# Attention, expert and shared feed-forward on one core: the second pair's projections woven between the first maxima, and the last token chain's second half spread over other steps

## The chip, the cores and the metric

The kernel runs on 1 core of one Trainium2 chip. The metric is the device time of one execution in microseconds. Five engines work beside each other, each through its own instructions in order: TensorE (PE in the profile, its weight loads PEld), VectorE (DVE), ScalarE (ACT), GpSimd (POOL) and SyncE, which issues DMAs (SPq is its DMA queue). They wait for one another by semaphores.

## The reference, cut to what matters

The input is 4 batches of 1024 tokens with 128 columns.

```python
x = x + layernorm(attention(layernorm(x)))     # 8 heads, width 64, softmax with a position bias
x = x + layernorm(ffn(layernorm(x)))
# ffn: shared = silu(x @ sg) * (x @ su) @ sd     (128 -> 1024 -> 128), every token
#      routed = 8 experts, 2 per token, at most 640 tokens each, chosen by a router;
#      silu(xg @ rg) * (xg @ ru) @ rd, weighted and added to the token's row
```

## The kernel before, in words

The attention runs in 8 groups (batch by half of the heads, 4 heads each). A group has 32 units: two heads' scores of a key block against half of the queries, each unit 4 score matmuls, an exponential on ACT, and later the product with the values. Between the units stands side work from a list with hand-made places (`at_unit(u, p)`): row maxima of the scores for the next group (a matmul into a side bank and a reduction on DVE, `max`), projections (`qk`: three matmuls on PE, a copy and two half copies on ACT, the low half on DVE), the value projection (`v`), and the token chain of a finished batch.

**The setup.** The list `FIRST` (L171) has no units beside it: the transposes of the normalised input (`ln1`), the first pair's four projections (`QK[0]`), `v`, the second pair's four projections (`QK[1]`), the 32 maxima of the first half, their transpose (`rows`), and the four projections of the next group. PE (L1417 to L1431) and DVE (L1903 to L1909) go through it in order. ACT (L1105 to L1116) does so too, but returns at once for a maximum; before the first maximum it copies the router's weights, casts the windows of the bias that the maxima add (`max_windows(0)`, tile devM), spreads constants for heads 2 and 3 into Q (`spread_constants`), and does `late_constants` (L1092): indicators, two casts, four more spreads, and six scalings of the shared weights. The maxima of heads 2 and 3 read the second pair's projections and the spread constants of those heads (L1316, L1319). Up to item 42 six PSUM banks are used in turn, afterwards three. On SP's queue stand in order: eight copies between Q and K tiles (`cross`, L637), which wait for all eight projections; five zero fills of the gather buffer, 528 KB each (L675); and `max_rows` (L652): the row maxima to DRAM and back into Q, after which the first scores may start.

**The last token chain.** The last batch's tokens go through it in two halves of 512: transpose of the attention's output and division (`otr`), transpose (`aT`), output projection (`y`), layer norm (`last_ln` "y": statistics; "x1": standardise, add to the input, statistics; "xf": standardise into xf, statistics), transpose (`xT`, two copies on ACT, a low half on DVE), router (`lg`, then `choose_last` on DVE), and positions (`pos`, then `assign_last`, which ends in the slots of the tokens). The reciprocal root between two of the steps is `power` on POOL (L772). The first half stands in the last attention group at the places `LAST_AT` (L204). The second half stands in the shared feed-forward of batch 0 at the steps `END_AT` (L2103), given as (batch, step).

The shared feed-forward (`shared`, L1471 on PE, L1133 on ACT, L1927 on DVE) has 16 steps to a batch. A step on PE is six matmuls of 512 columns into one of two buffers each of psS0 and psS1; ACT takes the silu of the first; DVE multiplies (L1934); ACT rounds the product (`hidden_hi`) and DVE takes its low half (`hidden_lo`, L1925). Step k+2 on PE waits for silu and product of step k. Steps 2 to 7 and 10 to 15 of a batch can also hold a sixth of a down projection (`down`, L1451), 15 or 18 matmuls of 128 columns; in batch 0 only steps 10 to 15 do. Hooks run at the end of a step on each engine.

POOL issues the scatters of the tokens to the experts' buffer: `scatter_last(h, k)` (L864) marks the rows and starts four indirect DMAs. It stands in one order with the `power` calls (L931 to L940). Afterwards SP loads the rows (`load_rows`, L721), once all are in the buffer, and PE transposes them (`rows_T`, L1512) after batch 1 of the shared part.

Of the kernel before, what the change touches and what calls it, by code (L numbers as in the profile page):

```python
# [141 lines left out]
def side_list(carried, kept, tokens, next_qk=4, more=()):  # L142
# [15 lines left out]
    for k, uses in split.items():  # L158
# [9 lines left out]
N_HALF = len(maxima(0, 1))  # L168


FIRST = [(0, *use) for use in [("ln1", 0, h) for h in range(NH)] + QK[0] + [("v",)] + QK[1] + maxima(0, 0)  # L171
         + [("mxp", 0, 0), ("rows", 0, 0)] + QK[0]]
N_FIRST = len([use for use in FIRST if use[1] not in HOOKS])
FIRST_NEXT = N_FIRST - len(QK[0])
# [8 lines left out]
def group_0():  # L183
# [4 lines left out]
    for b, k in ((1, 1), (2, 15), (3, 28)):  # L188
        for at, uses in ln1_at(b, k):
# [10 lines left out]
SIDE_0 = paced(group_0())  # L200
SIDE_1 = paced(side_list(CARRY_1, N_HALF - CARRY_EVEN, {5: [OTR[0]], 6: [OTR[1]]}))
SIDE_EVEN, SIDE_ODD = paced(LIST_EVEN), paced(LIST_ODD)
LAST_TOKENS = {0: [("xT", 0), ("xT", 1)], 4: [("lg",)], 5: [OTR[0]], 6: [OTR[1]], 8: [("pos",)]}
LAST_AT = ((18, 1, ("last", "otr", 0)), (19, 1, ("last", "aT", 0)), (20, 2, ("last", "y", 0)), (20, 2, ("last_ln", "y", 0)),  # L204
           (21, 2, ("last_ln", "x1", 0)), (22, 2, ("last_ln", "xf", 0)), (28, 1, ("last", "xT", 0)), (30, 1, ("last", "lg", 0)))
SIDE_7 = paced(woven(maxima(1, 1)[N_HALF - CARRY_ODD:], LAST_TOKENS) + [("mxp", 1, 1), ("rows", 1, 1)], cost_of(LIST_ODD)) + [
    (at_unit(u, p), *use) for u, p, use in LAST_AT]
assert [use[0] for use in SIDE_7] == sorted(use[0] for use in SIDE_7)
# [126 lines left out]
def sandwich_kernel(nc, x, W_qk, W_v, W_out, b_out, conv, router_w, rg, ru, rd, sg, su, sd, out):  # L335
    with ExitStack() as ctx:
# [75 lines left out]
        msq = sb("msq", [P, T])  # L412
        vare = sb("vare", [P, T])
        rstd = sb("rstd", [P, T])
        lg = sb("lg", [P, T, E])
        mx8 = sb("mx8", [P, T, E])
        ix8 = sb("ix8", [P, T, E], U32)
# [124 lines left out]
        s_scat = sem("rows_scattered")  # L542
        s_xfree = sem("rows_tile_free")
        s_tok = sem("vector_token_chain")
        s_last = sem("vector_last_token_chain")
        s_sig = sem("softmax_ready")
        s_wts = sem("weights_ready")
# [212 lines left out]
        def _(pool):  # L760
# [71 lines left out]
            for k in range(3):  # L832
                pool.wait_ge(s_swh, k + 1)
                pl.tensor_tensor(sw_lo[:, k, :], sw_st[:, k, :], sw_hi[:, k, :], ALU.subtract).then_inc(s_swl, 1)
            for e in range(E):
                pl.memset(iota8[:, e:e + 1], float(e)).then_inc(s_late, 1)
            pl.memset(cum[:].rearrange("p t e -> p (t e)"), 0.0).then_inc(s_late, 1)
# [37 lines left out]
                        in_=xfw[:, t, :], in_offset=None, bounds_check=SLOTS - 1,  # L875
                        oob_is_err=False).then_inc(s_scat, 16)

            def scatter(b):
                power(B + 3 * b + 2)
                pool.wait_ge(s_xf, b + 1)  # L880
                pool.wait_ge(s_slot, b + 1)
                hold(pool, s_ppass)
                for k in range(2):
                    own = dstf[:, k, bass.ds(b * T, T)]
                    pl.tensor_tensor(xfw[:, :, D], own, ones32[:, 0:T], ALU.mult).then_inc(s_mark, 1)
                    pool.wait_ge(s_mark, 2 * b + k + 1)
                    hold(pool, s_ppass)
                    for t in range(T):
                        pl.indirect_dma_start(  # L889
                            out=xg_dram, out_offset=bass.IndirectOffsetOnAxis(ap=slot[:, t, k:k + 1], axis=0),  # L890
                            in_=xfw[:, t, :], in_offset=None, bounds_check=SLOTS - 1,
                            oob_is_err=False).then_inc(s_scat, 16)
                    if k == 0:
                        pool.wait_ge(s_scat, SCAT * b + SCAT // 2)
                        hold(pool, s_ppass)
                pool.wait_ge(s_scat, SCAT * (b + 1))
                pool.sem_inc(s_xfree, 1)

            def standardise(src, dst, at):

# [25 lines left out]
            with pool.Fori(0, B - 2) as i:  # L926
# [1 line left out]
                clear_max(2 * i + 4, at_odd, SIDE_ODD, 0)  # L928
                scatter(i)
                first(at_even, SIDE_EVEN, i + 1)  # L930
            scatter(B - 2)  # L931
            for k in range(3):
                power(B + 3 * (B - 1) + k, slice(0, TH))
            scatter_last(0, 0)
            for k in range(2):
                power(B + 3 * B + k, slice(TH, T))
            scatter_last(0, 1)
            power(B + 3 * B + 2, slice(TH, T))
            for k in range(2):
                scatter_last(1, k)  # L940
# [58 lines left out]
        def _(act):  # L999
# [104 lines left out]

            for _, i, use in indexed(FIRST):  # L1105
                if i is None:
                    continue
                if use[0] == "v":
                    spread_constants((0, 1))
                if use == maxima(0, 0)[0]:  # L1110
                    act.wait_ge(s_rwT, 1)
                    copy(rwT[:], psO[:, 0:E]).then_inc(s_rwTc, 1)
                    max_windows(0)
                    spread_constants((2, 3))
                    late_constants()
                side_use(AT_FIRST, i, use, (1, 0, 1) if i >= FIRST_NEXT else (0, 0, 0), None)  # L1116
# [30 lines left out]
            def store_sums(b, hf):  # L1147
                act.wait_ge(s_dn, 2 * b + hf + 1)
                scaled(shf[:, b * N + hf * HALF:b * N + (hf + 1) * HALF],
                       psO[:, hf * HALF:(hf + 1) * HALF], 1.0 / (WSCALE * HSCALE)).then_inc(s_shc, 1)  # L1150

            end_hooks = [{}, {}]
            for i, use in enumerate(END):
                b, k = END_AT[use[2:]]
                end_hooks[b].setdefault(k, []).append(lambda i=i, use=use: side_use(AT_END, i, use[1:], None, B - 1))
# [417 lines left out]
        def _(dve):  # L1573
# [181 lines left out]
            def last_ln(at, schedule, stage, h):  # L1755
# [3 lines left out]
                if stage == "y":  # L1759
                    i, = where(schedule, "last", "y", h)  # L1760
                    dve.wait_ge(m_free[at.bank(i)], at.count(i))
                    statistics(clast, lambda t: ysb[:, t, :], "variance", LN_EPS, False, ts)
                elif stage == "x1":
                    dve.wait_ge(s_rstd, k + 1)
                    for t in range(ts.start, ts.stop):
                        clast.mark(v.tensor_scalar(ysb[:, t, :], ysb[:, t, :], mv[:, t, 0:1], rstd[:, t:t + 1],
                                                ALU.subtract, ALU.mult))
                    clast.wait()
                    dve.wait_ge(s_xs, 16 * (B + 1) + 16 * b)
                    v.tensor_tensor(x1[:, b * T + ts.start:b * T + ts.stop, :], xs[:, ts, :], ysb[:, ts, :],  # L1770
                                    ALU.add).then_inc(s_x1, 1)
                    dve.wait_ge(s_x1, b + h + 1)
                    statistics(clast, lambda t: x1[:, b * T + t, :], "variance", LN_EPS, False, ts)
                else:
                    dve.wait_ge(s_rstd, k + 2)
                    dve.wait_ge(s_xfree, B)
                    for t in range(ts.start, ts.stop):
                        last = v.tensor_scalar(xf[:, t, :], x1[:, b * T + t, :], mv[:, t, 0:1], rstd[:, t:t + 1],
                                               ALU.subtract, ALU.mult)
                        if t < ts.stop - 1:  # L1780
                            clast.mark(last)
                    last.then_inc(s_xf, 1)
                    dve.wait_ge(s_xf, b + h + 1)
                    statistics(clast, lambda t: xf[:, t, :], "square", RMS_EPS, False, ts)

# [314 lines left out]
TOK_B = 1 + 2 * T + 1 + 2  # L2100
TOK_STEPS = TOK_A + TOK_B + T + 1 + 2 + 1 + 3 + 2

END_AT = {("pos", 0): (0, 1), ("otr", 1): (0, 1), ("aT", 1): (0, 2), ("y", 1): (0, 4), ("ln", "y"): (0, 4), ("ln", "x1"): (0, 6),  # L2103
          ("ln", "xf"): (0, 8), ("xT", 1): (0, 9), ("lg", 1): (0, 11), ("pos", 1): (0, 13)}

# [1 line left out]
_INS = ['L0_attn_x', 'L0_attn_W_qk', 'L0_attn_W_v', 'L0_attn_W_out', 'L0_attn_b_out', 'L0_attn_conv',  # L2107
# [22 lines left out]
```

## Time and profile before

| what | us |
|---|---|
| runs | 938.76, 937.86, 937.05 |
| median | 937.86 |
| the profiled execution's own time | 937.76 |
| its span, first to last instruction | 936.0 |
| PE busy | 840.2 (90%) |
| DVE busy | 678.5 (72%) |
| ACT busy | 591.9 (63%) |
| POOL busy | 271.2 (29%) |

Times in the rows count from the start of the span. In a timeline a row is an instruction, or a merged run of equal ones, with its start, its length, and in brackets the idle time of the engine before it and what ended that. Neighbours on an engine overlap a little, so the distance from one start to the next is what an instruction costs in a row of them. The clock column of a table by stretches is the granted clock of TensorE as a share of 2.4 GHz: 1.00 is that level, 0.50 the lower one of 1.2 GHz, and a value between is a mix of both.

### The profile page before, as it was taken

To read this page: it belongs to the slowest core of one execution; us is meant where nothing else is said; L and a number is where in the kernel's file an instruction comes from. 1 tells how busy PE (TensorE), PEld (TensorE's weight loads), DVE (VectorE), ACT (ScalarE), POOL (GpSimd) and SP (SyncE) were. 2 spreads that over 40 slices of the span, in tenths; PEclk is the share of its full clock that TensorE was granted. 3 is DMA by queue.
4 is the path that set the end of the run, shared out by engine and by line. 5 is a ranking of instruction groups with operands and counts; after the bars stand their busy time and mean duration, and the time that the engine had idled before them with its cause. 6 is when DMAs were issued, how large, how long until landed. Compare 5 with 4: busy or idle time off the path is not lost.

```text
span 936.0 us, 17655 instructions
## 1 busy us (share of the span) xinstructions
PE 840.2 (90%) x6275; PEld 417.3 (45%) x6275; DVE 678.5 (72%) x1624; ACT 591.9 (63%) x866; POOL 271.2 (29%) x276
## 2 busy tenths in 40 slices
PE   4469799999999999999899999999879999998773
PEld 2124244335434434534343443444446677764433
DVE  7678776676687677588578758762577778876994
ACT  6976447856765775684676667546545677767651
POOL 7130241001322043150215133025233024444773
PEclk9789999999999999999999999999989999999997
DMA  6420740040040041013004004000201123304311
GB/s 183 111 96 1 190 129 23 2 91 2 1 113 1 2 99 39 2 32 82 4 7 117 1 2 112 3 5 13 70 5 34 51 79 116 106 29 119 99 35 35
DMA packets 55051, 52.38 MB, mean 56 GB/s; under 512 B 5833, under 2 KB 41552, under 8 KB 54970
## 3 DMA queue, kind: packets, MB, share of 16 engines
q1 hardware_dynamic: 51642, 46.59, 18.6%
q0 software_dynamic: 3328, 4.73, 1.6%
q8 instruction: 49, 0.80, 0.4%
q14 instruction: 32, 0.26, 0.1%
HBM read 20.72 MB, written 16.02 MB: 39 GB/s over the span
## 4 chain that ended last, share of the span: by engine, by line
PE 67%; DVE 15%; ACT 6%; issue 5%; DMA 2%; POOL 2%; SPq 1%; DVEq 0%; ACTq 0%; POOLq 0%
PE psX L1370 12%; PE psX L1321 11%; PE psS L1396 10%; PE psS L1397 10%; DVE mxh L1711 3%; PE psS L1447 3%; DVE probs L1925 3%; PE psS L1448 2%; PE psS L1449 2%; PE psS L1399 2%; PE psX L1447 2%; PE psX L1449 2%; PE psX L1448 2%; DVE V L1934 2%; PE psX L1324 1%
## 5 line engine op out<-in xcount | busy, mean ns | idle before, releaser
L1711 DVE TENSOR_REDUCE mxh<-psX 128x1 f32<-128x512 f32 x496 | 325.0, 687 | 109.6 <-PE psX L1324 68.4
L1057 ACT ACTIVATE probs<-psS 128x1024 f32<-128x1024 f32 x256 | 260.1, 1024 | 179.6 <-PE psS L1399 130.7
L1396 PE MATMUL psS<-Q,K 128*128 128x512 f16 x512 | 194.2, 379 | 3.2 <-issue 2.3
L1397 PE MATMUL psS<-Q,K 128*128 128x512 f16 x512 | 194.1, 379 | 0.0
L1321 PE MATMUL psX<-K,Q 128*128 128x512 f16 x496 | 180.7, 385 | 10.9 <-DVE mxh L1711 6.9
L1370 PE MATMUL psX<-probs,V 128*32 128x512 f32 x1024 | 137.2, 608 | 0.1
L1321 PEld LDWEIGHTS psX<-K,Q 128*128 128x128 f16 x496 | 46.3, 98 | 118.4 <-issue 63.2
L1399 PEld LDWEIGHTS psS<-devS,both_of 128*128 128x128 f16 x576 | 56.0, 97 | 68.3
L775 POOL TENSOR_TENSOR rstd<-vare,mhalf 128x4 f32<-128x4 f32 (+1 forms) x27 | 36.0, 1335 | 165.2 <-DVE vare L1594 153.5
L1396 PEld LDWEIGHTS psS<-Q,K 128*128 128x128 f16 x512 | 50.3, 98 | 60.7 <-ACT probs L1057 14.1
L860 POOL MEMSET Q<- 1x2048 f16 x12 | 21.6, 1798 | 183.8 <-PE psX L1292 183.5
L1399 PE MATMUL psS<-devS,both_of 128*128 128x84 f16 (+2 forms) x576 | 71.3, 197 | 0.0
L947 POOL DMA_INDIRECT y_dram<-K,dst_of x40 | 41.0, 1025 | 91.7 <-ACT K L1004 81.9
L1447 PE MATMUL psS<-xT,sw_hi 128*128 128x512 f16 x128 | 50.5, 395 | 18.5 <-DVE V L1934 14.2
L1324 PE MATMUL psX<-devM,flip 128*128 128x148 f16 x308 | 66.0, 214 | 0.0
L1934 DVE SCALAR_TENSOR_TENSOR V<-V,psS 128x512 f32<-128x512 f32 x64 | 43.6, 685 | 27.9 <-PE psS L1449 14.8
L1397 PEld LDWEIGHTS psS<-Q,K 128*128 128x128 f16 x512 | 49.9, 97 | 23.4
L1001 ACT ACTIVATE probs<-V 128x512 f16<-128x512 f32 x64 | 40.1, 626 | 26.9 <-DVE V L1934 26.6
L1139 ACT ACTIVATE V<-psS 128x512 f32<-128x512 f32 x64 | 37.5, 590 | 23.8 <-PE psS L1449 23.6
L889 POOL DMA_INDIRECT xg_dram<-xfw,slot x48 | 47.1, 982 | 18.3 <-issue 13.8
L1001 ACT ACTIVATE pair_hi<-psX 128x512 f16<-128x512 f32 x59 | 35.2, 596 | 27.2 <-PE psX L1292 27.0
L1925 DVE TENSOR_TENSOR probs<-V,probs 128x512 f16<-128x512 f32 x64 | 51.2, 801 | 0.6
(255 smaller groups left out, 1617.4 us busy)
## 6 DMA issues: line engine op xcount, KB each, us to landing
xs<-in_L_attn_x_dram SPq DMA_DIRECT2D x8, 512.0 KB, 5.0
Q<-Q SPq DMA_DIRECT2D x16, 256.0 KB, 4.1
K<-K SPq DMA_DIRECT2D x16, 256.0 KB, 4.5
Q<-QL SPq DMA_DIRECT2D x16, 256.0 KB, 4.8
K<-KL SPq DMA_DIRECT2D x16, 256.0 KB, 5.1
y_dram<-xfw SPq DMA_DIRECT2D x8, 512.0 KB, 6.3
xg_dram<-xfw SPq DMA_DIRECT2D x5, 528.0 KB, 5.6
K<-xg_dram SPq DMA_DIRECT2D x8, 330.0 KB, 3.0
```

Source lines behind the costliest of these rows:

```text
L1001: return nc.scalar.activation(dst, src, ACT.Copy)
L1057: nc.scalar.activation(probs[:, u % 8, :], psS[u % 2][:], ACT.Exp, scale=SCALE).then_inc(s_exp, 1)
L1321: last = mm(dst, Q1[:, hd, qt * P:(qt + 1) * P], K1[:, hd, h * HALF:(h + 1) * HALF], start=True, stop=not pieces)
L1324: last = mm(dst[:, a:z], flip[:], devM[:, hd, c:c + z - a], start=False, stop=True)
L1370: last = mm(psO[32 * g:32 * g + 32, 0:HALF], V[:, hg, t, g, :], probs[:, slot, (g % 2) * HALF:(g % 2 + 1) * HALF], start=(t == 0), stop=(t ...
L1396: mm(o, K1[:, hd, kt], Q1[:, hd, cols], start=True, stop=False)
L1397: last = mm(o, K2[:, hd, kt], Q2[:, hd, cols], start=False, stop=not pieces)
L1399: last = mm(o[:, x:z], both_of[of][:], devS[:, hd, c:c + z - x], start=False, stop=j == len(pieces) - 1)
L1447: mm(o, l_hi, r_hi, start=start, stop=False)
L1711: v.tensor_reduce(mxh[:, a, g * TH + qt % TH, h:h + 1], src, AX_X, ALU.max).then_inc(free, 1)
L1925: v.tensor_tensor(hS[:, hf, c, 1, :], ut[:, kk % 2, :], hS[:, hf, c, 0, :], ALU.subtract).then_inc(s_h, 1)
L1934: v.scalar_tensor_tensor(ut[:, k % 2, :], th[:, k % 2, :], HSCALE / WSCALE, psS[1][:, (k % 2) * HALF:(k % 2 + 1) * HALF], ALU.mult, ALU.mu ...
```

## The change

In `FIRST` the second pair's four projections move behind the 3rd, 6th, 9th and 12th maximum. On ACT the router copy and the cast of the windows stay before the first maximum; the spread for heads 2 and 3 and `late_constants` move to the middle of the maxima.

In the last attention group the previous batch's `lg`, `pos` and `otr` change order, and the last batch's first half takes slightly earlier places. In the second half the steps are spread from (0,0) to (1,4), where before they stood from (0,1) to (0,13). The two standardise steps of the second half move from DVE to ACT, as `Identity` with scale `rstd` and bias `shift`; POOL works out `shift` = -mean * rstd by two more small multiplications (`shifted`). In the last full `scatter`, a `power` goes ahead of the wait for the DMAs.

```diff
+FIRST = [(0, *use) for use in [("ln1", 0, h) for h in range(NH)] + QK[0] + [("v",)]
+         + woven(maxima(0, 0), {3 * (k + 1): [use] for k, use in enumerate(QK[1])})
          + [("mxp", 0, 0), ("rows", 0, 0)] + QK[0]]
...
-LAST_TOKENS = {0: [("xT", 0), ("xT", 1)], 4: [("lg",)], 5: [OTR[0]], 6: [OTR[1]], 8: [("pos",)]}
-LAST_AT = ((18, 1, ("last", "otr", 0)), (19, 1, ("last", "aT", 0)), (20, 2, ("last", "y", 0)), (20, 2, ("last_ln", "y", 0)),
-           (21, 2, ("last_ln", "x1", 0)), (22, 2, ("last_ln", "xf", 0)), (28, 1, ("last", "xT", 0)), (30, 1, ("last", "lg", 0)))
+LAST_TOKENS = {0: [("xT", 0), ("xT", 1)], 2: [("lg",)], 5: [("pos",)], 6: [OTR[0]], 7: [OTR[1]]}
+LAST_AT = ((18, 0, ("last", "otr", 0)), (19, 0, ("last", "aT", 0)), (20, 1, ("last", "y", 0)), (20, 2, ("last_ln", "y", 0)),
+           (21, 2, ("last_ln", "x1", 0)), (22, 2, ("last_ln", "xf", 0)), (28, 0, ("last", "xT", 0)), (29, 1, ("last", "lg", 0)))
...
-            def scatter(b):
+            def scatter(b, last=False):
...
+                if last:
+                    power(B + 3 * (b + 1), slice(0, TH))
                 pool.wait_ge(s_scat, SCAT * (b + 1))
                 pool.sem_inc(s_xfree, 1)
+            def shifted(k, ts):
+                power(B + 3 * B + k, ts)
+                pl.tensor_tensor(shift[:, ts], mv[:, ts, 0], rstd[:, ts], ALU.mult).then_inc(s_shift, 1)
+                pool.wait_ge(s_shift, 2 * k + 1)
+                pl.tensor_tensor(shift[:, ts], shift[:, ts], minus[:, ts], ALU.mult).then_inc(s_shift, 1)
...
-            scatter(B - 2)
-            for k in range(3):
+            scatter(B - 2, last=True)
+            for k in range(1, 3):
                 power(B + 3 * (B - 1) + k, slice(0, TH))
             scatter_last(0, 0)
-            for k in range(2):
-                power(B + 3 * B + k, slice(TH, T))
+            shifted(0, slice(TH, T))
             scatter_last(0, 1)
+            shifted(1, slice(TH, T))
             power(B + 3 * B + 2, slice(TH, T))
...
                     max_windows(0)
+                if use == maxima(0, 0)[len(maxima(0, 0)) // 2]:
                     spread_constants((2, 3))
                     late_constants()
...
+            def last_standardise(stage):
+                act.wait_ge(s_shift, 2 if stage == "x1" else 4)
+                if stage == "xf":
+                    act.wait_ge(s_xfree, B)
+                for t in range(TH, T):
+                    src = ysb[:, t, :] if stage == "x1" else x1[:, (B - 1) * T + t, :]
+                    last = nc.scalar.activation(ysb[:, t, :] if stage == "x1" else xf[:, t, :], src, ACT.Identity,
+                                                bias=shift[:, t:t + 1], scale=rstd[:, t:t + 1])
+                last.then_inc(s_lstd if stage == "x1" else s_xf, 1)
...
-                    for t in range(ts.start, ts.stop):
+                    for t in range(ts.start, ts.stop) if h == 0 else ():
...
+                    if h == 1:
+                        dve.wait_ge(s_lstd, 1)
...
-END_AT = {("pos", 0): (0, 1), ("otr", 1): (0, 1), ("aT", 1): (0, 2), ("y", 1): (0, 4), ("ln", "y"): (0, 4), ("ln", "x1"): (0, 6),
-          ("ln", "xf"): (0, 8), ("xT", 1): (0, 9), ("lg", 1): (0, 11), ("pos", 1): (0, 13)}
+END_AT = {("pos", 0): (0, 0), ("otr", 1): (0, 1), ("aT", 1): (0, 5), ("y", 1): (0, 7), ("ln", "y"): (0, 8), ("std", "x1"): (0, 10),
+          ("ln", "x1"): (0, 11), ("std", "xf"): (0, 13), ("ln", "xf"): (0, 14), ("xT", 1): (0, 15), ("lg", 1): (1, 1),
+          ("pos", 1): (1, 4)}
```

## Rows read from the trace of the kernel before

**Rows 1.** Waits from 664 to 745 us: total, times, longest.
```profile
PE psX L1338 <- DVE attn L1720: 3.3, 1, 3.3
PE psS L1447 <- DVE V L1934: 2.9, 1, 2.9
PE psX L1351 <- DVE xfw L1778: 2.3, 1, 2.3
```

**Rows 2.** Busy time by stretch of 5 us; the clock is the column after POOL.
```profile
670.00:675.00 5.00, 2.12 (x9) 1.14 (x10) 3.68 (x18) 1.10 (x3) 1.64 (x3) 0.86 0.01 3
675.00:680.00 5.00, 5.00 (x27) 3.12 (x26) 2.58 (x4) 2.22 (x5) 2.52 (x3) 0.80 0.05 11
...
690.00:695.00 5.00, 3.52 (x11) 1.84 (x12) 4.75 (x18) 2.57 (x5) 4.06 (x4) 0.57 0.04 12
695.00:700.00 5.00, 5.00 (x47) 3.96 (x45) 2.58 (x4) 1.12 (x2) 1.17 (x2) 0.75 0.02 6
```

**Rows 3.** Timeline of PE: start of the shared part, and the experts' first transposes.
```profile
665.01 0.39 PE L1447 MATMUL psS<-xT,sw_hi 128*128 128x512 f16 x1
...
665.67 0.38 PE L1447 MATMUL psS<-xT,sw_hi 128*128 128x512 f16 x1
...
740.36 0.71 PE L1515 MATMUL psX<-ident,K 128*128 128x128 f32 x5
```

**Rows 4.** Timeline of DVE: x1 and xf of the second half, and two step operations.
```profile
684.29 1.11 DVE L1766 TENSOR_SCALAR attn<-attn,mv,rstd 128x128 f32<-128x128 f32 x4
...
686.16 0.87 DVE L1582 BATCH_NORM_STATS2 bst<-x 128x6 f32<-128x128 f32 x4
...
687.59 0.69 DVE L1934 SCALAR_TENSOR_TENSOR V<-V,psS 128x512 f32<-128x512 f32 x1
688.20 0.69 DVE L1925 TENSOR_TENSOR probs<-V,probs 128x512 f16<-128x512 f32 x1
...
690.22 1.11 DVE L1778 TENSOR_SCALAR xfw<-x,mv,rstd 128x128 f32<-128x128 f32 x4
```

**Rows 5.** Timeline of DVE: first and last operation of the second half's positions.
```profile
705.06 0.75 DVE L1811 TENSOR_TENSOR cum<-cum,psX 128x8 f32<-128x8 f32 x4
...
707.33 0.17 DVE L1829 TENSOR_SCALAR slot<-flat 128x8 uint32<-128x8 f32 x1
```

**Rows 6.** Timeline of SP's queue: the experts' rows are loaded.
```profile
722.36 21.00 SPq L722 DMA_DIRECT2D K<-xg_dram  x3
```

**Rows 7.** Groups by line on ACT, from 745 us.
```profile
L1238 ACT ACTIVATE attn<-attn,wts 128x128 f32<-128x128 f32 x8 | 2.6, 390 | 4.6 <-DMA attnT<-y_dram 4.5
```

**Rows 8.** DMA issues of the page: KB each, median us to landing.
```profile
xg_dram<-xfw SPq DMA_DIRECT2D x5, 528.0 KB, 5.6
K<-xg_dram SPq DMA_DIRECT2D x8, 330.0 KB, 3.0
```

**Rows 9.** Timeline of ACT in the setup.
```profile
26.34 0.57 ACT L1001 ACTIVATE pair_hi<-psX 128x512 f16<-128x512 f32 x1
...
34.24 0.70 ACT L1001 ACTIVATE devM<-probs 128x592 f16<-128x592 f32 x1
...
57.41 0.60 ACT L1001 ACTIVATE pair_hi<-psX 128x512 f16<-128x512 f32 x1 [5.06 <-PE psX L1292]
...
65.15 2.13 ACT L1057 ACTIVATE probs<-psS 128x1024 f32<-128x1024 f32 x2
```

**Rows 10.** The chain of waits in the setup: the 32 reductions.
```profile
36.03 19.24 DVE mxh L1711 x32
```

**Rows 11.** Timeline of SP's queue in the setup.
```profile
34.11 0.63 SPq L647 DMA_DIRECT2D Q<-Q  x1
...
42.55 6.28 SPq L675 DMA_DIRECT2D xg_dram<-xfw  x5
56.51 0.33 SPq L658 DMA_DIRECT2D m_dram<-mrow  x1
```

**Rows 12.** Timeline of PE: the first score matmul.
```profile
60.70 0.38 PE L1396 MATMUL psS<-Q,K 128*128 128x512 f16 x1 [0.41 <-DMA Q<-m_dram]
```

More of the change, by code:

```diff
@@ L168 @@
 N_HALF = len(maxima(0, 1))
-FIRST = [(0, *use) for use in [("ln1", 0, h) for h in range(NH)] + QK[0] + [("v",)] + QK[1] + maxima(0, 0)
+FIRST = [(0, *use) for use in [("ln1", 0, h) for h in range(NH)] + QK[0] + [("v",)]
+         + woven(maxima(0, 0), {3 * (k + 1): [use] for k, use in enumerate(QK[1])})
          + [("mxp", 0, 0), ("rows", 0, 0)] + QK[0]]
@@ L414, in sandwich_kernel @@
         rstd = sb("rstd", [P, T])
+        minus = sb("minus", [P, T])
+        shift = sb("shift", [P, T])
         lg = sb("lg", [P, T, E])
@@ L544, in sandwich_kernel @@
         s_tok = sem("vector_token_chain")
+        s_shift = sem("row_shift_ready")
+        s_lstd = sem("last_rows_standardised")
         s_last = sem("vector_last_token_chain")
@@ L834, in _ @@
                 pl.tensor_tensor(sw_lo[:, k, :], sw_st[:, k, :], sw_hi[:, k, :], ALU.subtract).then_inc(s_swl, 1)
+            pl.memset(minus[:], -1.0)
             for e in range(E):
@@ L1150, in store_sums @@
                        psO[:, hf * HALF:(hf + 1) * HALF], 1.0 / (WSCALE * HSCALE)).then_inc(s_shc, 1)
+            def last_standardise(stage):
[7 more added lines that the diff above has]
+                last.then_inc(s_lstd if stage == "x1" else s_xf, 1)
             end_hooks = [{}, {}]
+            for stage in ("x1", "xf"):
+                b, k = END_AT["std", stage]
+                end_hooks[b].setdefault(k, []).append(lambda stage=stage: last_standardise(stage))
             for i, use in enumerate(END):
@@ L1776, in last_ln @@
                     dve.wait_ge(s_xfree, B)
-                    for t in range(ts.start, ts.stop):
+                    for t in range(ts.start, ts.stop) if h == 0 else ():
                         last = v.tensor_scalar(xf[:, t, :], x1[:, b * T + t, :], mv[:, t, 0:1], rstd[:, t:t + 1],
@@ L1781, in last_ln @@
                             clast.mark(last)
-                    last.then_inc(s_xf, 1)
+                    if h == 0:
+                        last.then_inc(s_xf, 1)
                     dve.wait_ge(s_xf, b + h + 1)
```

## The prediction, made before the change was run

> **What bounds the kernel now.** I read the page first: TensorE is busy for nine tenths of the span, and the chain that ended last runs mostly through its matmuls, so time is won where PE stands still or runs at its lower clock. The table by stretches then shows two such places, the setup and the first 35 us of the shared feed-forward; those are the two that the change touches.
>
> In the shared part, the list of waits from 664 to 745 us shows PE held three times by the last token chain: 3.3 us for the division of `otr` (PE's transposes `aT` stand in order behind step 2), 2.9 us for a product that VectorE takes late because x1 is ahead of it, and 2.3 us for the standardised rows of xf, together 8.5 us [rows 1]. After the gaps the granted clock is below 1.00 [rows 2]. A stretch of 5 us at 0.86 is 2 x 0.14 x 5 = 1.4 us at the lower level (1.2 GHz), and the four stretches give 1.4 + 2.0 + 4.3 + 2.5 = 10.2 us, of which half, 5.1 us, is lost. So 13.6 us of the 75.35 us from the first shared matmul to the experts' first transposes (665.01 to 740.36) [rows 3] can be won at most; slightly less, as some of the slow time is also idle.
>
> The reason is a narrow balance. A step of six matmuls costs PE 2 x 0.66 = 1.3 us [rows 3], and VectorE 2 x 0.61 = 1.2 us (distance of its two step operations) [rows 4]. In steps without a down projection VectorE has next to nothing to spare, and there stand x1 with 3.3 us (684.29 to 687.59: standardise 1.1, add 0.8, statistics 1.4) and xf, which begins with another 1.1 us of standardising [rows 4].
>
> **The change part by part: the last chain.** A step with a sixth of a down projection takes PE longer: 16 matmuls of 128 columns are as many columns as 4 of 512, 4 x 0.22 = 0.9 us, so 2.2 us a step. There VectorE has 1.0 us free per step. Six such steps in batch 0 give 6 us. They now have to hold x1 without its standardising (2.2 us), xf without it (the statistics 1.4 and two small operations, 1.7) and the low half of `xT` (one operation, 0.6): 4.5 us. That fits. The same steps of batch 1 take `pos`, 2.4 us (705.06 to 707.50) [rows 5].
>
> What stays on VectorE in the tight steps 0 to 9 is `pos` of the first half (2.4 us), `otr` (about one operation of a step, 0.6) and the statistics of y (1.4). Because `aT` now stands at step 5, PE no longer waits for `otr` itself; it waits for its buffers. While `pos` runs PE can finish step 2 and the first half of step 3, 1.3 us; product 1 comes 2.4 + 0.6 us after product 0, so PE idles 1.7 us, and 0.6 more behind `otr`. The statistics of y fall behind the 1.8 us or so that PE spends on the projection y (an estimate: eight float32 matmul pairs), and cost PE nothing; without that cover they would cost 1.4 us. At the turn to batch 1 the statistics of xf and VectorE's low half of `xT` delay product 15, on which PE's step (1,1) waits: about 1.1 us. New idle time: 1.7 + 0.6 + 1.1 = 3.4 us, at the full clock if no gap is long enough to lose it. **Gain 13.6 - 3.4 = 10.2 us.**
>
> The hand-overs are new waits. ScalarE waits in hook 10 and hook 13 for POOL's `shift`; behind it in order stand the silus of steps 11 and 14, and behind these PE's steps 13 and 16. POOL's own order decides: `shifted(0)` comes after the first scatter pass, which ends long before step 10; `shifted(1)` comes after the second pass. From the last slot to SP's load, two passes and their landing take 722.36 - 707.50 = 14.9 us [rows 5, 6], so one is at most 7.5 us, and it starts when `shifted(0)` is done, about 1.5 us after y's statistics. Counting steps of 2.2 us from there, x1's variance and the end of the pass come at nearly the same moment, in step 12; `shift` is ready in step 13. ScalarE's four standardises cost 4 x 0.39 = 1.6 us by the nearest row (a copy with a scale from memory, 390 ns [rows 7]), in steps where it has silu and rounding, 1.2 us of 2.2. PE is two steps ahead, so I put both at nothing; the cover is those two steps, and if it is gone each hand-over costs its lateness in full. POOL's two multiplications and the constant fill are small and off every path: nothing. In the last attention group PE has no slack; `otr` one place earlier may wait for ScalarE's copy: 0 to 0.6 us, taken as 0.2. The earlier `lg` and `pos` there start the scatter some microseconds sooner, hidden behind PE: nothing.
>
> The end of the chain moves the other way: `pos` of the second half is at step (1,4). I find it done 46 us after the start of the stage, at about 711.2, against 707.5 now. With 14.9 us for the two passes SP loads the rows at 726.1, and they land 3.0 us later [rows 8], at 729.1. PE needs them at 740.4 - 10.2 = 730.2. So the chain is hidden with 1 us to spare; a gain over 11.3 us in this stage would be lost again here.
>
> Here a rule bears on the sum. Rows 2 show the clock at the lower level after each long gap. The Trainium skill (TensorE: Matmul & The Clock Gate, section "Why this matters for your kernels") says the same: a long idle gap between bursts of matmuls puts the array back to half rate. The trace of before agrees (0.86 and 0.57 in the stretches with the gaps). If the short gaps that I leave at steps 3 and 4 act in this way, it is the second rival below; no row shows a gap of 1.7 us in this stage.
>
> **The setup.** Now the cast of the windows comes at 34.24, behind the copies of four projections [rows 9]. After the change it comes at 26.5, when the spread ahead of them is done (26.34 [rows 9]), 7.7 us earlier; the first reduction is then at 28.3 in place of 36.03. VectorE takes 19.24 / 32 = 0.60 us each [rows 10], and 36 items now, 21.6 us, plus about 1.1 us until the first woven projection is copied: it ends at 51.0 where it ended at 55.3, **4.2 us earlier**. Two things stand behind it.
>
> ScalarE: its four projections took 7.7 us (26.34 to 34.1 [rows 9]) and must now wait for PE's first three maxima, so they run from about 30.6 to 38.3. The late constants begin there, 3.35 us later than now, and end at 52.35 + 3.35 = 55.7 (57.41 - 5.06 is the end now [rows 9]). The copies of the next group's projections, now from 57.41 to 65.15 behind 5.06 us of idle time [rows 9], follow without a pause from 55.7 and end at 63.4: 1.7 us earlier.
>
> SP: the eight `cross` copies wait for the last projection's low half, about 39.2 in place of 34.11; the zero fills behind them begin at 47.6 instead of 42.55 and are issued until 53.9 [rows 11]. The store of the row maxima stands behind them in SP's order, so it goes out at 53.9 at the earliest, and if it lands only after the fills (5.6 us from issue [rows 8]) it waits some 3.5 us more. From its issue to the first score pass 60.70 - 56.51 = 4.2 us [rows 11, 12]. The first scores then come between 58.1 and 61.6, against 60.70 [rows 12]. Near the late end, to which I lean because the fills use the DMA engines fully, PE has idled and starts at the lower clock; the first exponential comes at about 64.5 instead of 65.15 [rows 9]. Bounds: a gain of 1.7 us (ScalarE's end) and a loss of 1.5 us (late scores and a slow start). I take a **gain of 0.5 us**.
>
> **Sum.** 10.2 - 0.2 + 0.5 = 10.5 us. The profiled execution took 937.76 us, 0.1 from the median of 937.86; predicted is 927.3 us.
>
> **The rivals.** (1) Forecast as above, 925 to 930 us: 0.60. (2) The short gaps at steps 3 and 4 and at step 17, or late hand-overs, bring the lower clock. The first two stretches of rows 2 hold 3.4 us of it, 1.7 lost; twice that, with the lateness that caused it, costs 3.4 to 5 us: about 931.5. For it: PE's gaps come close together. Against: all are shorter than those of before. 0.18. (3) The setup keeps its whole 4.2 us, because the store does not queue behind the fills and PE, not ScalarE, bounds the first units: 923.6. Against: ScalarE's work only moves. 0.10. (4) Slower: POOL's one order. If both variances miss their place and each `shifted` waits out a scatter pass, ScalarE, and behind it PE, stand still for up to 7.5 us twice, 14.9 us, with another 5.1 us of slow clock: 20 - 10.5 = 9.5 us slower, 947. It decides the sign once the two hand-overs together are more than 10.5 us late. For it: the second pass ends just when x1's variance comes. Against: the first pass ends some 7 us before it is needed. 0.08. (5) The change doesn't do what it says: VectorE stays the bound in steps 0 to 15, or the chain ends so late that PE waits for the experts' rows and loses what it won, 936 to 938: 0.04.
>
> **How the numbers follow.** About 0.2% (1.9 us) is what a measurement of this kernel can tell from no change. Faster: (1), (2), (3), 0.88; within: (5), 0.04; slower: (4), 0.08. The range from 923.5 to 932.5 takes in the bounds of the setup and most of the second case, and leaves out about 0.18.
>
> **What would show it.** In the profile after: no wait of PE for `otr` or xf, a clock of 1.00 from 665 to 730, at most 4 us of PE idle there, standardises on ScalarE in steps 10 and 13 with PE going on; the experts' first transposes near 729.5 and no wait of PE for their rows. In the setup: first reduction near 28, last near 51, ScalarE without a pause from 38 to 63, and the row maxima's store directly behind the zero fills. It is wrong if PE waits behind ScalarE's hooks, if the clock falls between steps 2 and 6, or if PE waits for the rows of the experts.

## The result, and the profile after

The changed kernel takes 934.28 us (median of 16 runs, 930.77 to 936.88) against 937.62 us before (median of 16, 936.28 to 939.54): ratio 0.9965, 95% interval 0.9953 to 0.9977. It is faster by 3.3 us where 10.5 were predicted, and lies 1.8 us above the range. Its runs spread over 6.1 us, those of before over 3.3. The profiled execution took 936.63 us (span 934.9, clock 0.971), near the top of that spread; a single profile of this kernel has to be read with that in mind.

**The shared part did what was asked of it.** The list of waits of the changed kernel from 669 to 745 us:

```profile
PE psS L1477 <- DVE V L1967: 3.1, 4, 1.4
PE psS L1477 <- DVE K L2004: 1.7, 1, 1.7
PE psX L1386 <- DVE xT L1725: 0.5, 1, 0.5
PE psX L1381 <- ACT xfw L1175: 0.2, 1, 0.2
```

The wait for `otr` (3.3) of [rows 1] is gone, the one for xf has shrunk from 2.3 to 0.2, and what is left is short (the second row belongs to the experts, and the kernel before has it too). The stretches, with the clock behind POOL:

```profile
670.00:680.00 10.00, 8.47 (x45) 3.91 (x44) 7.46 (x25) 6.86 (x11) 3.48 (x4) 1.00 0.37 112
680.00:690.00 10.00, 10.00 (x68) 6.06 (x66) 8.61 (x22) 7.30 (x13) 2.54 (x4) 1.00 0.01 3
690.00:700.00 10.00, 9.78 (x100) 6.45 (x99) 7.06 (x18) 5.89 (x13) 6.88 (x10) 1.00 0.04 10
700.00:710.00 10.00, 8.00 (x46) 4.21 (x44) 8.51 (x35) 7.44 (x15) 1.01 (x1) 0.84 0.00 0
```

The low clock of [rows 2] is gone up to 700. Behind a hole at 700 to 705 it comes back for a while. PE's timeline at the two ends of the stage, and SP's at the load of the experts' rows:

```profile
669.25 0.39 PE L1477 MATMUL psS<-xT,sw_hi 128*128 128x512 f16 x1
...
737.45 0.72 PE L1545 MATMUL psX<-ident,K 128*128 128x128 f32 x5
...
733.08 0.80 SPq L727 DMA_DIRECT2D K<-xg_dram  x2
```

The stage takes 737.45 - 669.25 = 68.20 us where it took 75.35 [rows 3]. But it starts 4.24 us later than before, at 669.25 instead of 665.01. The loss lies ahead of the stage and is the real surprise.

**The setup moved as predicted, and gave nothing.** Timelines of the changed kernel, VectorE, ScalarE, SP, PE:

```profile
28.21 0.69 DVE L1741 TENSOR_REDUCE mxh<-psX 128x1 f32<-128x512 f32 x1 [3.68 <-PE psX L1354]
50.31 0.68 DVE L1741 TENSOR_REDUCE mxh<-psX 128x1 f32<-128x512 f32 x1
...
56.44 0.57 ACT L1016 ACTIVATE pair_hi<-psX 128x512 f16<-128x512 f32 x1
64.15 1.02 ACT L1072 ACTIVATE probs<-psS 128x1024 f32<-128x1024 f32 x1
...
47.75 2.51 SPq L680 DMA_DIRECT2D xg_dram<-xfw  x2
53.98 1.14 SPq L663 DMA_DIRECT2D m_dram<-mrow  x1
58.59 1.31 SPq L668 DMA_DIRECT2D Q<-m_dram  x2
...
61.46 0.59 PE L1426 MATMUL psS<-Q,K 128*128 128x512 f16 x1 [2.39 <-DMA Q<-m_dram]
```

The maxima end at 51.0 instead of 55.3, but the store at 53.98 lands only 4.6 us later, behind the fills, and the first exponential is at 64.15 instead of 65.15 [rows 9]. Scores then start at the lower clock (0.59 us a matmul against 0.38 in [rows 12]). At the second store of row maxima the kernels are level, 93.07 against 93.14.

**Where the 1.1 us of the two profiled spans come from**, by marks of the two timelines (the store of row maxima is one mark a group): setup +0.07 us; one turn of the loop -1.4; from the last attention group's first store to its second -1.7; from there to the shared part -1.1; shared part +7.15; from the experts to the end -1.8. Before rounding the sum is +1.1.

### The profile page after: what moved, and what is told of

Its sections match the earlier page's. It is cut to its first block, busy times and chain, and to the rows that moved or that the text cites. A ratio compares the mean times of both kernels' runs of the same rounds, so it can differ in the third digit from the quotient of the medians.

```text
span 934.9 us, 17662 instructions
## 1 busy us (share of the span) xinstructions
PE 846.1 (90%) x6275; PEld 420.0 (45%) x6275; DVE 675.4 (72%) x1616; ACT 594.3 (64%) x874; POOL 273.6 (29%) x281
## 4 chain that ended last, share of the span: by engine, by line
PE 66%; DVE 13%; issue 6%; ACT 6%; POOL 3%; SPq 3%; DMA 3%; DVEq 0%; ACTq 0%; POOLq 0%
PE psX L1400 12%; PE psX L1351 11%; PE psS L1426 10%; PE psS L1427 10%; PE psS L1477 3%; DVE probs L1958 2%; PE psS L1479 2%; PE psS L1478 2%; PE psS L1429 2%; PE psX L1479 2%; PE psX L1477 2%; PE psX L1478 2%; DVE V L1967 1%; DVE mxh L1741 1%; PE psX L1354 1%
## 5 line engine op out<-in xcount | busy, mean ns | idle before, releaser
L1741 DVE TENSOR_REDUCE mxh<-psX 128x1 f32<-128x512 f32 x496 | 325.6, 687 | 117.9 <-PE psX L1354 75.3
L1426 PE MATMUL psS<-Q,K 128*128 128x512 f16 x512 | 196.3, 383 | 5.2 <-DMA Q<-m_dram 2.4
L1427 PE MATMUL psS<-Q,K 128*128 128x512 f16 x512 | 196.0, 383 | 0.0
L1477 PE MATMUL psS<-xT,sw_hi 128*128 128x512 f16 x128 | 50.1, 391 | 18.8 <-DVE V L1967 14.7
L1354 PE MATMUL psX<-devM,flip 128*128 128x148 f16 (+1 forms) x308 | 66.4, 216 | 0.0
L1478 PE MATMUL psS<-xT,sw_hi 128*128 128x512 f16 x128 | 50.0, 390 | 0.0
L1479 PE MATMUL psS<-xT,sw_lo 128*128 128x512 f16 x128 | 49.7, 388 | 0.0
```

What stands on the lines that cost most here:

```text
L1354: last = mm(dst[:, a:z], flip[:], devM[:, hd, c:c + z - a], start=False, stop=True)
L1426: mm(o, K1[:, hd, kt], Q1[:, hd, cols], start=True, stop=False)
L1427: last = mm(o, K2[:, hd, kt], Q2[:, hd, cols], start=False, stop=not pieces)
L1477: mm(o, l_hi, r_hi, start=start, stop=False)
L1478: mm(o, l_hi, r_lo, start=False, stop=False)
L1479: return mm(o, l_lo, r_hi, start=False, stop=stop)
```

## The experiments

Twelve kernels ran, in three groups. The kernel before was timed anew with each group; its median was 938.02, 937.81 and 937.30 us, so kernels of different groups are best compared by their ratios. The five columns on the right are worked out from marks of each profiled execution: one turn of the loop (stores at 437 and 482 us in the kernel before), the last attention group (from the store at 592.5 to the first shared matmul), the shared part (from there to the experts' first transposes), and from there to the end of the span.

```
                           median  95% of ratio      loop  group  shared   end
before                     937.62                   44.77  72.48   75.35  195.6
changed                    934.28  0.9953-0.9977    46.20  75.33   68.20  197.4
e1_setup_only              937.74  0.9984-1.0010    46.39  72.48   73.42  195.8
e2_chain_only              933.92  0.9942-0.9977    46.23  75.28   66.56  197.1
e3_end_only                932.04  0.9910-0.9950    44.95  72.48   66.55  197.5
e4_last_group_only         939.23  1.0000-1.0023    44.96  73.66   74.72  195.5
e5_shift_first             930.99  0.9907-0.9939    46.47  75.33   65.30  197.4
e6_end_shift_first         930.01  0.9903-0.9930    44.73  72.48   65.31  195.5
e7_end_on_vector           928.66  0.9887-0.9916    44.82  72.48   65.27  196.0
e8_setup_freed             924.15  0.9838-0.9872    45.02  72.48   65.30  195.8
e9_freed_no_weave          928.88  0.9903-0.9929    46.14  72.47   65.29  195.7
e10_scalings_moved_only    929.96  0.9908-0.9937    46.70  72.48   65.29  196.0
e11_fills_moved_only       927.76  0.9882-0.9911    46.41  72.47   65.30  195.6
e12_freed_on_vector        923.69  0.9847-0.9877    44.93  72.48   65.33  195.8
```

### The change taken apart

**e1_setup_only**: the kernel before with the first hunk of the diff and the moved late constants alone.

```diff
-FIRST = [... + QK[0] + [("v",)] + QK[1] + maxima(0, 0)
+FIRST = [... + QK[0] + [("v",)] + woven(maxima(0, 0), {3 * (k + 1): [use] for k, use in enumerate(QK[1])})
...
+                if use == maxima(0, 0)[len(maxima(0, 0)) // 2]:
                     spread_constants((2, 3))
```

> The kernel before with the woven setup alone (and the late constants moved to the middle maximum). Theory: the earlier maxima (first reduction near 28.2, last ends near 51.0) are eaten by ScalarE's order and the row maxima's way behind the zero fills, so the first exp comes 1 us earlier, the third none, and the time is that of before, 937.6 within 0.7 us; the last group starts where it did (shared stage at 665.0 within 0.5, unless the clock differs in the loop). Rival: the weave shifts the loop's phase and so costs the 1.4 us that the changed kernel lost at 447 to 454: then 939. Other rival, a gain that a later loss hid in the changed kernel: 933.5.

937.74 us: no change. Its second store is at 93.57, so what the weave wins is eaten within the setup. Its loop lost 1.6 us in the profiled execution, yet the median did not move, which speaks against the rival that the weave shifts the loop; and e6, e8 and e12 have the weave and a short turn.

**e2_chain_only**: the changed kernel with these two places as they were.

> The changed kernel with the setup of before: the token chain's part alone (last attention group's order, the spread of the second half, ScalarE's standardising). Theory: the same time as the changed kernel, 934.3 within 0.8 us, with the shared stage starting 2 to 4 us later than before's 665.0 and about 7 us shorter than before's 75.35. Rival (the setup is what the changed kernel's gain comes from): 937.

933.92 us, as the changed kernel. The whole gain is the chain's.

**e3_end_only**: as e2, and the last attention group's order as it was.

```diff
-LAST_TOKENS = {0: [("xT", 0), ("xT", 1)], 2: [("lg",)], 5: [("pos",)], 6: [OTR[0]], 7: [OTR[1]]}
+LAST_TOKENS = {0: [("xT", 0), ("xT", 1)], 4: [("lg",)], 5: [OTR[0]], 6: [OTR[1]], 8: [("pos",)]}
...
```

> As the last one, with the last attention group's order of before too: only the spread of the second half over the shared stage and ScalarE's standardising. Theory (the group's new order cost about 2.8 us, 1.7 by logits right behind a wait and 1.1 in the turns after): shared stage starts at 665 to 666, time about 931.5, 2 to 4 us under the chain's part together. Rival (the loss ahead of 669 was chance of the clock and no work of the new order): the same as the chain's part together within 0.7 us, 934. Second rival: without the earlier slot positions the first slots come later, the second scatter pass starts later and the second hand-over with it: over 935.

932.04 us, 1.9 under e2; the group takes 72.48 us, as before, instead of 75.28, and the shared part is the same length, 66.55 against 66.56. So the earlier logits and positions bought nothing behind the group.

**e4_last_group_only**: the kernel before with that order alone.

> The kernel before with the last attention group's order of the changed one alone. Theory: the group ends 2 to 4 us later (shared stage from 667 to 669) and nothing is won behind it, so 940.5 (939.5 to 941.5). Rival (chance of the clock): 937.6 within 0.7 us, the shared stage from 665.

939.23 us, 1.2 over the kernel before. The group is 1.2 us longer, less than the 2 to 4 expected. The previous batch's 16 logit matmuls (`lg`) now stand right behind a wait for VectorE's low half of `xT`. In the kernel before a maximum of 512 columns stood at that wait, and the logits behind it (PE's timeline):

```profile
608.08 0.60 PE L1321 MATMUL psX<-K,Q 128*128 128x512 f16 x2 [0.30 <-DVE xT L1695]
```

PE's timeline of the changed kernel and of e4, and the stretch behind it in each:

```profile
609.56 2.07 PE L1386 MATMUL psX<-rwT,attnT 128*128 128x8 f32 x16 [0.39 <-DVE xT L1725]
```

```profile
612.00:616.00 4.00, 4.00 (x24) 1.54 (x22) 2.68 (x29) 1.80 (x2) 0.00 (x0) 0.68 0.01 2
```

```profile
608.50 1.92 PE L1356 MATMUL psX<-rwT,attnT 128*128 128x8 f32 x16 [0.39 <-DVE xT L1695]
```

```profile
611.00:615.00 4.00, 4.00 (x32) 1.79 (x31) 3.40 (x31) 2.04 (x2) 0.00 (x0) 1.00 0.00 2
```

The order and the wait are the same in both, but in the changed kernel the clock falls behind them, to 0.68, and PE gets 24 matmuls done where e4 gets 32. This happened in three of the four profiles with this order (group 75.3 us) and in none of the ten with the old one; why e4 was spared stays open. The other 1.1 us are there in all four, between the group's second store and the shared part. In that part the kernel before has no wait of PE that the profile shows, and the changed kernel has two (PE's timeline), ahead of the last batch's `otr` for ScalarE's copy, and ahead of its `lg` for the low half of `xT`:

```profile
642.50 0.63 PE L1363 MATMUL psX<-ident,Osb 128*128 128x128 f32 x4 [0.27 <-ACT Osb L1016]
...
662.99 1.03 PE L1386 MATMUL psX<-rwT,attnT 128*128 128x8 f32 x8 [0.54 <-DVE xT L1725]
```

These are 0.8 us; in the other 0.3 PE is busy longer (35.66 us in this part against 35.36).

### The second hand-over

Timelines of the changed kernel around it: VectorE's variance, GpSimd, ScalarE, VectorE's product, PE.

```profile
695.80 0.17 DVE L1624 TENSOR_SCALAR vare<-mv 128x4 f32<-128x4 f32 x1
...
695.60 0.97 POOL L879 DMA_INDIRECT xg_dram<-xfw,slot  x1 [0.30 <-issue]
696.58 1.52 POOL L780 TENSOR_TENSOR rstd<-vare,mhalf 128x4 f32<-128x4 f32 x1
698.28 0.40 POOL L910 TENSOR_TENSOR shift<-mv,rstd 128x4 f32<-128x4 f32 x1 [0.18 <-POOL rstd L780]
698.75 0.20 POOL L912 TENSOR_TENSOR shift<-shift,minus 128x4 f32<-128x4 f32 x1
...
698.99 1.65 ACT L1175 ACTIVATE xfw<-x,shift,rstd 128x128 f32<-128x128 f32 x4 [1.73 <-POOL shift L912]
...
701.15 0.69 DVE L1967 SCALAR_TENSOR_TENSOR V<-V,psS 128x512 f32<-128x512 f32 x1 [2.53 <-ACT V L1155]
...
704.72 0.39 PE L1477 MATMUL psS<-xT,sw_hi 128*128 128x512 f16 x1 [1.36 <-DVE V L1967]
```

It is read from top to bottom. The variance is there just after the last transfer of the pass is issued, so GpSimd is 0.6 us late, and its operations behind the pass take 1.5 and 0.4 us where the first hand-over's took 1.0 and 0.2. ScalarE stands 1.73 us, the activation of the next gate is behind its 1.65 us of standardising, VectorE stands 2.53 us for it, and PE, two steps ahead, still loses 1.36.

**e5_shift_first**: the hand-over ahead of the pass.

```diff
+            shifted(1, slice(TH, T))
             scatter_last(0, 1)
-            shifted(1, slice(TH, T))
```

> The changed kernel with the second hand-over computed ahead of the second scatter pass on GpSimd instead of behind it. Theory (the second hand-over is late by the pass): the variance is there at 695.8, so the shift comes about 1.2 us after it, near 697.1 instead of 698.95; ScalarE's standardise starts near 697.2 instead of 699.0, VectorE's 2.53 us wait for the gate's activation at 701 falls to under 1, TensorE's 1.36 us at 704.7 goes, and the stage is 1.2 to 2 us shorter: 933.0 (932.2 to 933.6) against the changed kernel's 934.3. Rival (the stall is ScalarE's own queue, four standardises of 0.4 us ahead of an activation, whenever they come): stage the same within 0.4 us, 934.3. Second rival (the second pass is moved into the third root and the slots): first slots later than 718, TensorE waits for its rows ahead of the experts, 935 or more.

930.99 us, 3.3 under the changed kernel, and more than the 0.7 to 2.1 expected. GpSimd's timeline of e5 (its stage starts 0.68 us later):

```profile
696.73 1.01 POOL L780 TENSOR_TENSOR rstd<-vare,mhalf 128x4 f32<-128x4 f32 x1 [5.69 <-DVE vare L1624]
697.91 0.20 POOL L910 TENSOR_TENSOR shift<-mv,rstd 128x4 f32<-128x4 f32 x1 [0.18 <-POOL rstd L780]
698.19 0.20 POOL L912 TENSOR_TENSOR shift<-shift,minus 128x4 f32<-128x4 f32 x1
```

From the stage's start the shift is ready 1.24 us earlier (28.46 us against 29.70), and the stage is 65.30 us, 1.25 under e2's 66.56: the lateness went through to PE in full. The changed kernel's own stage is another 1.65 longer, since there the clock fell behind the hole at 704 (0.84 in the stretch above). How often it falls there is not known, so of the 3.3 us between the medians 1.25 are shown to be the lateness. In e2 the same hole had no such effect (the same stretch of e2):

```profile
700.00:710.00 10.00, 8.00 (x62) 4.67 (x60) 8.49 (x35) 7.44 (x16) 1.01 (x1) 1.00 0.00 0
```

**e6_end_shift_first**: e5 with the last attention group's old order.

> The same, with the last attention group's order of before as well (woven setup kept). Theory: both gains add, since one lies ahead of the shared stage and one in it: 1.2 us under the spread alone (932.0), so 930.8 (930.0 to 931.6). Rival as for the last one: 932.0 within 0.6.

930.01 us. By the columns both gains are there and add (72.48 and 65.31); the median is 1.0 under e5, where the two profiles' groups differ by 2.85 us.

**e7_end_on_vector**: the kernel before with nothing changed but END_AT; the standardises stay on VectorE.

```diff
+END_AT = {("pos", 0): (0, 0), ("otr", 1): (0, 1), ("aT", 1): (0, 5), ("y", 1): (0, 7), ("ln", "y"): (0, 8), 
+          ("ln", "x1"): (0, 11), ("ln", "xf"): (0, 14), ("xT", 1): (0, 15), ("lg", 1): (1, 1),
+          ("pos", 1): (1, 4)}
```

> The kernel before with nothing changed but the steps of the second half's chain (the changed kernel's), the standardises left on VectorE. It asks how much of the gain is the steps' and how much is ScalarE's help. Theory: the steps make the gain; 1.0 to 1.5 us of standardising on VectorE, in a stretch where it is busy 7 to 8.6 of 10 us, cost less than the hand-over over GpSimd and ScalarE's queue, so 932.0 within 1 us, as with ScalarE, with no lower clock from 670 to 700. Rival (VectorE was full, so the hand-over is what lets the steps work): TensorE waits for VectorE's product at steps 10 and 13, 1 us or more each, and the lower clock follows: 934 to 936.

928.66 us, 5.6 under the changed kernel and 2.3 below the range expected, from one table of steps. Its stage in two stretches:

```profile
665.83:700.83 35.00, 32.70 (x238) 18.84 (x234) 29.65 (x86) 22.49 (x39) 12.14 (x13) 1.00 0.14 44
700.83:731.10 30.27, 29.94 (x288) 19.91 (x287) 26.70 (x68) 20.30 (x36) 10.04 (x11) 1.00 0.09 26
```

The clock is full throughout, and PE idles 2.6 of 65.27 us. All of this is waits for VectorE, but it is no more than with ScalarE's help (2.7 us in e6), though VectorE is busy 29.65 of the first 35 us here and 27.37 in e6. The steps make the gain; ScalarE's help is worth nothing here.

### What ate the setup's gain

**e8_setup_freed**: e6, with the row maxima ahead of the zero fills on SP, and ScalarE's six scalings of the shared weights in the first attention group (GpSimd's low halves, which wait for them, go behind its layer norms).

```diff
+            max_rows(0, 0, AT_FIRST, FIRST, 0, 0)
             for c in range(SLOTS // P // T):
                 sp.dma_start(rows_of[...], xfw[...]).then_inc(s_xgz, 16)
-            max_rows(0, 0, AT_FIRST, FIRST, 0, 0)
...
+                    if first and u in (3, 5, 7):
+                        scaled_weights((u - 3) // 2)
```

> As the second of these, with the two things changed that ate the setup's gain: the row maxima's store and load go ahead of the gather buffer's zero fills, and ScalarE's six scalings of the shared weights (1.04 us each, 50.8 to 56.4) go from ahead of the next group's copies into the first attention group. Theory (4.2 us of earlier maxima were eaten by ScalarE's order and by the queue): first exp near 60.5 instead of 64.15, scores near 57 instead of 61.5; 2 to 3.5 us of it last, since the scalings fill ScalarE in the first group: 928 (927 to 929.5) against 930.8. Rival (TensorE's own work sets the first group's start, or the scalings delay the exps as much): the same as the second one within 0.7 us.

924.15 us, 5.9 under e6 and better than expected; the two profiled executions are 3.8 us apart (927.89 and 924.11). The second store of row maxima is at 88.95 us: 4.6 us ahead of e6 (93.56), and 4.2 ahead of the kernel before, all that the maxima had won.

**e9_freed_no_weave**: e8 with the setup's order of before. **e10_scalings_moved_only** and **e11_fills_moved_only**: e8 with one of its two moves taken back.

> The last kernel (freed setup, 924.15) without the weave: the first pair's maxima follow all projections, as before the change, but the fills and the scalings stay where that kernel has them. Theory (the weave brings the maxima 4.2 us forward, and the two moves only let that through): the last maxima end near 55.2 as before the change, the row maxima are there near 60, the first exp stays within 1.5 us of before's 65.15 and most of the gain is gone: 928.5 to 930.5. Rival (the weave is worth nothing in itself, the two moves make the whole gain): 924.2 within 0.8.

> The freed setup with the zero fills back ahead of the row maxima's store: only ScalarE's scalings are moved. Theory (two walls stand one behind the other, and each alone stops all but a little): the row maxima land near 61 as in the changed kernel, first scores 61.4, first exp 63 instead of 64.15: 929.3 (928.5 to 930.3) against 930.0 with both in place and 924.15 with both moved. Rival (ScalarE's order is the only wall): 924 to 925.5.

> The freed setup with ScalarE's scalings back: only the zero fills are moved. Theory: scores near 57 to 58, but ScalarE's copies for the next group end at 64.1 as before and the first exp stays at 64.15, so 930.0 within 0.8. Rival (the queue is the only wall): 924 to 925.5, first exp near 60.5.

e9: 928.88 us. The last maximum is at 54.57 and the first exponential at 65.13, as before the change; the moves without the weave give nothing in the setup (second store 93.20), and its ratio is that of e6 (0.9916 and 0.9917). e10: 929.96 us. The first exponential is at 64.32, where 63 was expected; timelines of PE and ScalarE of e10:

```profile
61.70 0.59 PE L1430 MATMUL psS<-Q,K 128*128 128x512 f16 x1 [5.16 <-DMA Q<-m_dram]
...
64.32 1.02 ACT L1073 ACTIVATE probs<-psS 128x1024 f32<-128x1024 f32 x1 [3.37 <-PE psS L1433]
```

ScalarE is done at 60.9 and stands 3.37 us: the queue is the wall. e11: 927.76 us, where 930.0 was expected. First scores at 59.39, but ScalarE's copies end at 64.4 and the first exponential follows there: ScalarE is the wall. Its second store is at 92.38, 1.2 us ahead of e6, but one profile can't show so little at this mark: e3, with the setup of before, has it at 94.37, 1.2 us behind the kernel before. By the ratios (0.9896 against 0.9917, with intervals that overlap) it is 2 us ahead. So there were two walls one behind the other: moving the scalings alone let through nothing, moving the fills alone at most about a third of what both let through.

The Trainium skill (DMA: Bandwidth & Descriptors, section "Queues, rings and completion order") says that on each DMA engine the descriptors of a queue are consumed in ring order. The traces agree: issued behind the fills the store took 4.6 us (53.98 to 58.59), ahead of them 1.45 (52.18 to 53.63, below).

**e12_freed_on_vector**: the kernel before with e7's steps, the weave and e8's two moves; no hand-over.

> The kernel before with the steps of the second half's chain, the weave and the freed setup, the standardises left on VectorE (no hand-over at all). Theory: the shared stage is as long as with ScalarE and the second hand-over first (65.3 us), so the time is 924.2 within 0.8; the hand-over's code is worth nothing. Rival (ScalarE's help is worth its 1 us on VectorE somewhere): 925 to 926.

923.69 us, ratio 0.9862 (0.9847 to 0.9877): level with e8 by the ratio (0.9855), without the hand-over's code, and well under both kernels. SP, PE and ScalarE in its setup (timelines):

```profile
52.18 0.34 SPq L659 DMA_DIRECT2D m_dram<-mrow  x1
53.63 1.29 SPq L664 DMA_DIRECT2D Q<-m_dram  x2
56.38 4.15 SPq L677 DMA_DIRECT2D xg_dram<-xfw  x5
...
56.54 0.38 PE L1402 MATMUL psS<-Q,K 128*128 128x512 f16 x1 [0.38 <-DMA Q<-m_dram]
...
60.82 2.13 ACT L1059 ACTIVATE probs<-psS 128x1024 f32<-128x1024 f32 x2
```

Scores start 4.2 us earlier than before the change [rows 12], at full clock, and the first exponential 4.3 earlier [rows 9].

## Why the prediction was wrong, step by step

- **Gain of the shared part, 10.2 us: right once its surroundings are.** With the lateness of the second hand-over removed, eight versions (e5 to e12) take 65.27 to 65.33 us, 10.05 under the 75.35 against which the sum was made. The old schedule itself took 73.42 and 74.72 in e1 and e4, where less of it fell to the lower clock, so by execution the gain is 8 to 10 us. The gaps foreseen at steps 3 and 4 (1.7 and 0.6) came as 1.17 and 0.36 and did not bring the lower clock. What the working did not see is that the steps alone were enough: by its own sums x1, xf and the low half with their standardises on VectorE are 4.5 + 2.2 = 6.7 us in 6 us of room, and yet e7's stage is as short.
- **"PE is two steps ahead, so I put both at nothing": failed for the second hand-over.** The working had seen that variance and pass end at the same moment, and did not price it. It cost 1.25 us in all (e2 against e5), and 1.65 more in the execution in which the clock fell behind the hole. The first one cost PE nothing. This is the second rival's mechanism, but it alone would not have left the range.
- **"the earlier `lg` and `pos` ... hidden behind PE: nothing": failed, and in the profiles it cost most.** In a group where PE has no slack, both `lg` that moved up now meet VectorE's low half of `xT`. The new order cost 1.1 us in every profile and 1.7 more in three of four, and the earlier slots were worth nothing (e2 against e3). The term beside it, `otr` one place earlier, taken as 0.2, came as a wait of 0.27, which is part of that 1.1. In the medians the order costs less, 1.0 to 1.9 us (e4, e3 against e2, e6 against e5).
- **The setup: its moments came within 0.8 us (ScalarE's copies ended at 64.1 instead of 63.4), the gain was 0.07 us instead of 0.5.** The late end of the range for the scores was the true one. The third rival (4.2 us kept) named the two walls, the store behind the fills and ScalarE; e8 keeps the 4.2 us once both are away.
- **The chain's end:** SP's load came 14.9 us behind the last slot (718.2 to 733.1), as worked out, and PE did not wait for the rows. The slots themselves came 49 us after the start of the stage instead of 46; in e5, without the late hand-over, it was 46.4.
- **Left out of the sum:** that PE at its new, denser schedule would not have the full clock everywhere else. The profiled execution lost 1.4 us in the loop and 1.8 behind the experts, with no instruction there changed. The loop's turn takes either time whatever was edited (last section), so its 1.4 can't be put down to the change. For the end this is less clear, as the three kernels with the late hand-over are all among the four with a long end. How much of the changed median of 934.28 this makes up stays open.

With 10.05 as the gain and 0.07 for the setup, the terms that were mis-sized (1.25, 1.1, 1.7) bring the sum to 6.1 us; the clock's 1.65 in the stage, 1.4 in the loop and 1.8 at the end bring it to about the 1.1 us between the two profiled executions. The medians, 3.3 us apart, lie between.

## What to carry to other kernels

In a stage without slack every operation that is moved to a place where it has to wait is paid for, and an "earlier" that nothing behind it needs gives nothing back: find the reader that is late before moving the writer. When work is brought forward, follow its result through every in-order queue to the reader and count the walls: two in a row hide each other, and undoing one shows little (e10, e11) where undoing both gives all (e8). And try the schedule alone before adding an engine's help: a table of step numbers (e7) gave all that the same steps with a new hand-over gave (e6).

## What the runs showed of the hardware

The same wait can bring the lower clock in one execution and not in another. In the loop PE has a 2.3 us gap in both kernels at the same place (PE's timeline and stretches, first before, then after):

```profile
450.12 0.39 PE L1396 MATMUL psS<-Q,K 128*128 128x512 f16 x1 [2.30 <-issue]
```

```profile
450.00:460.00 10.00, 8.41 (x58) 4.22 (x59) 4.72 (x7) 7.32 (x12) 5.23 (x3) 1.00 0.01 2
```

```profile
450.08 0.39 PE L1426 MATMUL psS<-Q,K 128*128 128x512 f16 x1 [2.29 <-issue]
```

```profile
450.00:460.00 10.00, 9.06 (x53) 4.52 (x53) 3.83 (x6) 7.00 (x11) 4.00 (x3) 0.83 0.01 2
```

Over the fourteen profiles this turn took 44.7 to 45.0 us in seven and 46.1 to 46.7 in the other seven, with nothing between and no relation to what was edited that shows. The gap is there in all fourteen (2.3 to 2.8 us); behind it the clock of the next 5 us is 1.00 in the seven short turns and 0.66 to 0.69 in the seven long ones. The end, too, has two lengths: 195.5 to 196.0 us in ten, 197.1 to 197.5 in four, where the last products ran at a lower clock (the changed kernel's last 8 us of products):

```profile
907.45:915.45 8.00, 7.92 (x87) 5.98 (x87) 6.21 (x13) 4.09 (x7) 0.67 (x2) 0.79 0.01 2
```

The four are the changed kernel, e2, e3 and e5: all three with the late hand-over, and one without it. Why those four and not the others stays open. The Trainium skill (TensorE: Matmul & The Clock Gate, section "What's actually happening") says of a kernel's first matmuls that the point at which the clock rises varies from run to run; the loop's turn shows the like in the middle of a kernel. A loss of some 1.5 us that one trace shows is therefore not yet a loss of the kernel: look for it in a second one.
